# Side work laid beside the heads by a balance of TensorE's and VectorE's time per third of a head

## The chip, the core and the metric

The kernel runs on one core of a Trainium2 chip. The metric is the device time of one execution in microseconds; the kernel was executed three times, and one more execution was profiled.

## What is computed

The input x has 8 batch items of 512 tokens of 128 channels. Two layers are applied in turn; each is a feed-forward part at half weight, an attention, and a feed-forward part at half weight again, each on a layer norm of x and added to x:

```python
x = x + 0.5 * ffn0(norm(x))   # router of 3 layers, top 2 of 8 experts, capacity 80 per expert and item
x = x + attn0(norm(x))        # 16 heads, causal softmax, folded latent projections
x = x + 0.5 * ffn0(norm(x))
x = x + 0.5 * ffn1(norm(x))   # sigmoid(xr Wr) * (relu(xk Wk)^2 Wv), xr and xk mix a token with the one before
x = x + attn1(norm(x))        # 16 heads, mask by blocks of 64
x = x + 0.5 * ffn1(norm(x))
```

The router's softmax gives the two scales of a token. A token's place among the 80 of its expert is the count of tokens ahead of it that chose the same expert; tokens beyond are dropped.

## The kernel before

The kernel sends its own instructions to each engine, in one fixed order per engine, with semaphores between them. After a setup of weights there is one list, the plan, which every engine walks through in the same order.

**Heads.** The 8 items go in pairs, and an attention of one item is an instance: 16 instances of 16 heads, 256 heads in all. Head step n does the row maxima for head n + 8 and the weights for head n. A head is cut into three thirds b (BANKS, line 51): query blocks of 512 columns, of 256 and 128, and of 384. In each third TensorE computes the scores with queries in rows (`by_query`, ps<-krep,qrep), and VectorE adds the mask and takes the maxima (`maxima`, line 1126, ps<-ps,mask and qmax). TensorE then computes the scores again with keys in rows (`by_key`, ps<-qrep,krep), ScalarE takes exponentials (prob, line 905), and GpSimd clears what the mask hides. Each kind of scores has two PSUM banks: `by_query` of a third waits until VectorE has finished the maxima of the third two before it, `by_key` until ScalarE has finished the exponentials of the third two before it. In three of four heads the value matmuls of the four heads before (`weigh`, ps<-prob,vaug) stand in the middle third.

**Side work.** Everything else is made of named steps, each with a part for some engines. A feed-forward of a pair is, per item: `stats`, `apply`, `turn` (layer norm and its transposes), `h1` x4 and `h2` x4 (the router's first two layers, one step per 128 hidden channels), `lg` and `lgt` (logits), then on VectorE `find`, `mark`, `weights`, `pos` (which slot a token has; called the router's tail here), the `send`s of GpSimd that scatter tokens to slots, `fetch` and `xd` (slots read back and transposed). For both items together: `f1` and `f2` (the two layers of an expert, f1 in two halves), `eo`, and per item `comb`, which adds the outcome to x. `dt` builds on VectorE the matrix that comb multiplies with. The second layer's feed-forward is `mix`, `ck`, `cr`, `cv`. `prepare` makes q, k and v of an instance: `stats`, `apply`, `turn`, `q`, `v`, `k`, `spread`, `rep`; the last two write parts of q and k to HBM and read them back, repeated, into qrep and krep, which the instance's first `by_query` waits for.

All steps that fill PSUM share two banks (`claim`, line 1162): the step after next waits until ScalarE or VectorE has read the bank. `NEXT` between two steps asks that the second stands in a later third.

**Planning.** `lay` (line 533) puts a list of steps into a stretch of thirds. It goes on to the next third at each NEXT and whenever the third has TensorE work of `each` or more, in the units of the table SHARE (line 527), and takes the smallest `each` with which the list fits:

```python
                    if step == NEXT or held >= each:
                        at, held = at + 1, 0
                    if step != NEXT:
                        found.append((at, step))
                        held += SHARE.get(step[0], 0)
```

Seven windows of head steps (-8 to 17, 19 to 49, 51 to 81, 83 to 113, 115 to 145, 147 to 177, 179 to 209) hold the feed-forwards of seven pairs. `each` comes out as 1 in four of them (one step with TensorE work in a third) and as 6 in the third, fifth and sixth. Preparations, projections and the last feed-forwards are laid by `lay` as well, in stretches of their own. Within a third, an engine does the scores' part first and then the steps in their order; on TensorE the value matmuls come after the steps.

Of the kernel before, what the change touches and what calls it, by code (L numbers as in the profile page):

```python
# [28 lines left out]
PAIR = 2  # L29
# [34 lines left out]
def macaron(nc, x, dq, uq, dkv, uk, uv, wo0, rw1, rb1, rw2, rb2, rw3, rb3, ew1, eb1, ew2, eb2,  # L64
            wq, bq, wk, bk, wv, bv, wo, bo, att_scale, w_r, w_k, w_v, mu_r, mu_k, out):
    ctx = ExitStack()
    with ctx:
# [454 lines left out]
        def prepare(a):  # L522
# [4 lines left out]
        SHARE = {"h1": 9, "h2": 35, "lg": 10, "xd": 5, "comb": 44, "f2": 11, "ck": 9, "cr": 9, "cv": 9, "q": 9, "k": 9,  # L527
                 "v": 9, "o": 9, "ya": 5, "turn": 5, "f1": 5, "eo": 4}
        MOST = 100
        FIRST, LAST = -LEAD, HEADS + NORM_AT + UNIT  # L530
        ticks = {(n, b): [] for n in range(FIRST, LAST + 1) for b in range(NB)}

        def lay(first, last, steps):
# [16 lines left out]
            for at, step in places(each):  # L550
                at = min(at, count - 1)
                ticks[first + at // NB, at % NB].append(step)

        def ready(a):

# [2 lines left out]
        def needed(a):  # L558

            return NH * a - LEAD  # L560
# [4 lines left out]
        def second(m):  # L565

            return [("fetch", m, 0)] + interleave([NEXT, NEXT] + arrived(m, 0), experts_norm(m, 1) + router(m, 1))

        def ahead(m):
# [13 lines left out]
        MARGIN = 6  # L583
        assert NH * 2 - LEAD - MARGIN >= NH - UNIT + TAKE_AT
        lay(FIRST + 4, FIRST + 4 + 4, prepare(1))
        lay(FIRST, needed(2) - MARGIN - 1,
            second(1)[BEHIND:] + ahead(1) + experts(1) + combine(1, 0) + combine(1, 1))

        MIXED = (3, 5, 6, 7)
        for k, m in enumerate((2, 3, 4, 5, 6, 7), 1):  # L590
            r = MIXED.index(m) if m in MIXED else None
            steps = second(m) + ahead(m) + experts(m) + combine(m, 0)
            if r is None:
                steps += combine(m, 1)
            else:
                steps += interleave(mixing(r, 0), combine(m, 1) + mixing(r, 1))
            lay(needed(PAIR * k) - MARGIN + 1, needed(PAIR * (k + 1)) - MARGIN - 1, steps)
        for a in range(INSTANCES):
            if layer_of(a) == 0:
                ticks[ready(a), 0].append(("add", a))  # L600
# [7 lines left out]
        def last_mixing(r, s):  # L608

            return mixing(r, s) + [("store", PAIR * (r % PAIRS) + s)]  # L610

        lay(needed(INSTANCES - PAIR) - MARGIN + 3, ready(INSTANCES - PAIR - 1) + 3, last_mixing(4, 0) + last_mixing(4, 1))
        lay(ready(INSTANCES - PAIR - 1) + 4, ready(INSTANCES - PAIR) - 1,
            last_mixing(5, 0) + last_mixing(5, 1) + last_mixing(6, 0) + last_mixing(6, 1))
        for s in range(PAIR):
            a = INSTANCES - PAIR + s
            lay(ready(a) + 3, min(ready(a) + NH - 1, LAST), last_mixing(2 * PAIRS - 1, s))

        plan = [(None, 0, [step for step in prologue if step != NEXT])] + [(*at, steps) for at, steps in sorted(ticks.items())]

# [789 lines left out]
```

## Time and profile before

| what | value |
| --- | --- |
| three runs, median (lowest to highest) | 1547.34 us (1545.16 to 1548.03) |
| profiled execution | 1545.28 us |
| its span, first to last instruction | 1543.5 us |
| mean granted TensorE clock | 0.924 of full |
| TensorE matmuls busy | 1325.0 us |
| VectorE busy | 930.4 us |
| ScalarE busy | 711.6 us |
| GpSimd busy | 561.5 us |

A busy engine isn't one at its peak: TensorE's matmuls are pipelined, and their ends are modelled. The engines are called PE (matmuls), PEld (TensorE's weight loads), DVE (VectorE), ACT (ScalarE), POOL (GpSimd) and SP in the rows.

### The profile page before, as it was taken

How to read it: one execution, taken by the hardware profiler on the slowest of the kernel's cores; microseconds unless marked ns; L12 is line 12 of the kernel's file. 1: busy time of each engine (PE TensorE's matmuls, PEld its weight loads, DVE VectorE, ACT ScalarE, POOL GpSimd, SP SyncE). 2: the span in 40 equal slices, each digit the busy share in tenths (PEclk: the TensorE clock that was granted, in tenths of full speed). 3: DMA queues.
4: the chain of work that ended last, by engine and by line, in shares of the span. 5: the costliest groups of instructions: out<-in, count | busy, mean ns of one | idle time of the engine just before them, and what ended most of it. 6: DMA issues, size and time to landing. Idle time of an engine off the chain costs nothing.

```text
span 1543.5 us, 25566 instructions
## 1 busy us (share of the span) xinstructions
PE 1325.0 (86%) x8280; PEld 746.9 (48%) x8280; DVE 930.4 (60%) x3688; ACT 711.6 (46%) x1491; POOL 561.5 (36%) x1287
## 2 busy tenths in 40 slices
PE   1878869999999989899999989799889798887885
PEld 1336534744475447544574347444655365443442
DVE  6113255775577556755756556854767477786772
ACT  1222224554455444444545444554546364555553
POOL 1122123443354335334434334434434333344331
PEclk9988878998999999899999999999999899988888
DMA  7000112111021102020212102020211112022000
GB/s 222 19 26 6 44 51 64 39 61 35 24 79 38 58 14 90 7 85 8 61 40 62 36 22 79 11 83 6 65 35 56 43 31 63 22 77 81 18 16 14
DMA packets 49194, 72.97 MB, mean 47 GB/s; under 512 B 7113, under 2 KB 40796, under 8 KB 44454
## 3 DMA queue, kind: packets, MB, share of 16 engines
q1 hardware_dynamic: 41398, 61.72, 13.2%
q10 hardware_dynamic: 3568, 6.22, 1.3%
q0 software_dynamic: 4096, 3.40, 0.8%
q8 instruction: 67, 1.10, 0.3%
q14 instruction: 65, 0.53, 0.1%
HBM read 51.76 MB, written 24.36 MB: 49 GB/s over the span
## 4 chain that ended last, share of the span: by engine, by line
PE 63%; DVE 22%; issue 5%; DMA 3%; ACT 2%; POOL 2%; SPq 1%; POOLq 0%; DVEq 0%; ACTq 0%
PE ps L1160 58%; DVE ps L1126 7%; DVE xn L974 2%; DVE stats L959 2%; PE ps L1172 2%; DMA krep<-k_out 2%; PE ps L1361 1%; DVE dispt L1089 1%; DVE qmax L1126 1%; DVE mv L962 1%; PE ps L1350 1%; POOL sent L768 1%; DVE x L1100 1%; DMA k_out<-kparts 1%; DVE dispt L1097 1%
## 5 line engine op out<-in xcount | busy, mean ns | idle before, releaser
L1126 DVE CUSTOM_DVE_ANT_0 ps<-ps,mask 128x512 f32<-128x512 f32 (+3 forms) x1024 | 487.7, 509 | 303.0 <-PE ps L1160 299.3
L905 ACT ACTIVATE prob<-ps 128x384 f32<-128x384 f32 (+1 forms) x768 | 396.7, 526 | 377.9 <-PE ps L1160 373.2
L799 POOL TENSOR_SCALAR_AFFINE_SELECT prob<-prob 128x128 f32<-128x128 f32 (+1 forms) x768 | 269.9, 357 | 607.8 <-ACT prob L905 603.7
L1160 PE MATMUL ps<-krep,qrep 96*128 96x512 bf16 (+3 forms) x1024 | 285.8, 321 | 91.6 <-DVE qmax L1126 73.6
L1160 PE MATMUL ps<-qrep,krep 99*128 99x512 bf16 (+3 forms) x1024 | 281.5, 317 | 3.8 <-ACT prob L905 3.1
L1160 PEld LDWEIGHTS ps<-krep,qrep 96*128 96x128 bf16 x1024 | 96.7, 100 | 338.7 <-DVE qmax L1126 207.1
L1160 PE MATMUL ps<-dispt,rw_sb 128*128 128x512 f32 x480 | 218.0, 600 | 2.5 <-ACT dispt L834 2.5
L1160 PE MATMUL ps<-prob,vaug 128*9 128x512 f32 (+3 forms) x2048 | 183.3, 454 | 0.0
L768 POOL DMA_INDIRECT sent<-xn,to_row x128 | 127.8, 998 | 89.7 <-DVE to_row L1027 49.8
L1126 DVE DVE_READ_ACCUMULATOR2_ANT qmax<- 128x1 f32 x1024 | 143.5, 140 | 0.0
L1160 PEld LDWEIGHTS ps<-dispt,rw_sb 128*128 128x128 f32 x480 | 90.3, 192 | 100.9 <-issue 95.2
L834 ACT ACTIVATE work<-ps,bias 128x512 f32<-128x512 f32 x60 | 41.2, 687 | 171.3 <-PE ps L1160 171.3
L761 POOL TENSOR_TENSOR rstd<-veps,half 128x4 f32<-128x4 f32 x48 | 49.0, 1022 | 185.2 <-DVE veps L964 185.2
L1160 PEld LDWEIGHTS ps<-qrep,krep 99*128 99x128 bf16 x1024 | 93.1, 102 | 31.3 <-ACT prob L905 14.0
L1160 PE MATMUL ps<-xd,ew_sb 128*128 128x160 f32 x512 | 92.9, 313 | 4.1 <-DVE xt L1080 2.0
L1160 PEld LDWEIGHTS ps<-xd,ew_sb 128*128 128x128 f32 x512 | 78.5, 196 | 14.1 <-DVE xt L1080 2.8
L1160 PE MATMUL ps<-hx,ew_sb 128*128 128x160 f32 x512 | 82.1, 303 | 2.0 <-ACT hx L854 0.8
L1160 PEld LDWEIGHTS ps<-hx,ew_sb 128*128 128x128 f32 x512 | 74.2, 191 | 10.9 <-issue 5.7
L1160 PE MATMUL ps<-xt,rw_sb 128*128 128x512 f32 x128 | 73.8, 672 | 3.0 <-ACT xt L819 2.8
L1160 PE MATMUL ps<-hx,dispt 128*128 128x128 f32 x640 | 74.2, 275 | 1.5 <-ACT hx L872 1.5
L1160 PEld LDWEIGHTS ps<-hx,dispt 128*128 128x128 f32 x640 | 73.3, 192 | 3.7 <-ACT hx L869 1.9
L1172 PE MATMUL ps<-ident,xn 128*128 128x128 f32 x192 | 40.2, 347 | 32.5 <-DVE xn L974 30.9
(163 smaller groups left out, 1497.9 us busy)
## 6 DMA issues: line engine op xcount, KB each, us to landing
qrep<-q_out SPq DMA_DIRECT2D x96, 192.0 KB
krep<-k_out SPq DMA_DIRECT2D x96, 192.0 KB
q_out<-qparts SPq DMA_DIRECT2D x16, 384.0 KB, 2.5
k_out<-kparts SPq DMA_DIRECT2D x16, 384.0 KB, 2.5
dispt<-sent SPq DMA_DIRECT2D x16, 342.5 KB, 3.2
ew_sb<-L_ffn_eW ACTq DMA_DIRECT2D x1, 2048.0 KB, 13.5
x<-L_attn_x SPq DMA_DIRECT2D x8, 256.0 KB, 5.2
sent<-xn,to_row POOLq DMA_INDIRECT x128
```

The lines of the kernel that those rows point to most:

```text
L761: pool.tensor_tensor(rstd[d][:, :], veps[d][:, :], half[:, :], ALU.pow).then_inc(ln_rstd[d], 1)
L768: pool.indirect_dma_start(out=sent[s], out_offset=bass.IndirectOffsetOnAxis(ap=to_row[s][:, k, t:t + 1], axis=0), in_=rows[s][:, t, :], in ...
L799: pool.affine_select(out=v, in_=v, compare_op=ALU.is_ge, fill=0.0, base=0, pattern=blocks_of + [[1, P]], channel_multiplier=-1).then_inc(c ...
L834: act.activation(dst(m, s)[:, c, :], bank(room(name, m, s, c)), ACT.Relu, bias=bias[:, col + c:col + c + 1]).then_inc(taken[nth[name, m, s ...
L905: act.activation(prob[:, k % PRING, PROB_AT[b]:PROB_TO[b]], bank(B0 + score_bank(k, b), 0, width(b)), ACT.Exp).then_inc(ex, 1)
L959: ins = dve.bn_stats(stats[d][:, t, :], xs[i][:, t, :])
L962: ins = dve.bn_aggr(mv[d][:, t, :], stats[d][:, t, :])
L974: ins = dve.tensor_scalar(xn[d][:, t, :], xs[i][:, t, :], mv[d][:, t, 0:1], rstd[d][:, t:t + 1], ALU.subtract, ALU.mult)
L1089: dve.scalar_tensor_tensor(dst, xdiff[s], bias[:, col:col + 1], xt[s][:, 0:T], ALU.mult, ALU.add).then_inc(mix[s], 1)
L1126: ins = dve.tensor_tensor_reduce(out=v, in0=v, in1=mask[:, T - size:T], scale=1.0, scalar=LOWEST, op0=ALU.add, op1=ALU.max, accum_out=qmax ...
L1160: return pe.matmul(o, left, right, start=start, stop=stop, skip_group_check=True)
L1172: ins = pe.transpose(bank(b, to * P, (to + 1) * P), src[:, t, :], ident[:, :])
```

## The change

The seven windows are planned by a new function, `lay_by_time`, instead of `lay`. It keeps two accounts, one in TensorE's and one in VectorE's time, with a second table, SHARE_DVE, for the latter. Every third pays `third` into each account, less what the heads themselves and already placed steps take there (THIRD_PE, THIRD_DVE, and WEIGH_PE for a middle third with value matmuls). A step that costs TensorE or VectorE time is placed only while that account is above zero; it may take it below, and the debt is carried on, while what is left over isn't. NEXT still asks for a later third. `third` is raised in steps of 0.25 until the list fits; it comes out as 16.25 for the first window, 17.75 for the second and fourth, 21.5 for the third, fifth and sixth, and 18.5 for the seventh. The windows are planned after the other stretches that lie in them, so that their steps are counted; in the plan they stand ahead of those within a third. The steps, their code and the ends of the windows are the same.

```diff
+        SHARE_DVE = {"stats": 14, "apply": 12, "lgt": 8, "find": 7, "mark": 3, "weights": 6, "pos": 12, "xd": 3, "dt": 4, "f1": 2,
+                     "f2": 1, "comb": 7, "q": 7, "k": 7, "mix": 23, "cv": 14, "add": 7, "o": 14}
+        THIRD_PE, THIRD_DVE, WEIGH_PE = 6, 8, 9
...
+        late = {}
+
+        def lay_by_time(first, last, steps):
+
+            count = NB * (last + 1 - first)
+
+            def places(third):
+                at, least, found = -1, 0, []
+                room_pe = room_dve = 0
+                for step in steps:
+                    if step == NEXT:
+                        least = max(least, at) + 1
+                        continue
+                    pe, dve = SHARE.get(step[0], 0), SHARE_DVE.get(step[0], 0)
+                    while at < least or (pe and room_pe <= 0) or (dve and room_dve <= 0):
+                        at += 1
+                        if at >= count:
+                            return None
+                        n, b = first + at // NB, at % NB
+                        beside = ticks.get((n, b), ())
+                        gain = third - THIRD_PE - (WEIGH_PE if b == 1 and n >= UNIT and n % UNIT < NB else 0)
+                        gain -= sum(SHARE.get(other[0], 0) for other in beside)
+                        room_pe = min(room_pe + gain, max(gain, 0))
+                        gain = third - THIRD_DVE - sum(SHARE_DVE.get(other[0], 0) for other in beside)
+                        room_dve = min(room_dve + gain, max(gain, 0))
+                    least = max(least, at)
+                    found.append((at, step))
+                    room_pe -= pe
+                    room_dve -= dve
+                return found
+
+            third = 8
+            while places(third) is None:
+                third += 0.25
+                assert third < MOST
+            for at, step in places(third):
+                late.setdefault((first + at // NB, at % NB), []).append(step)
...
-        lay(FIRST, needed(2) - MARGIN - 1,
-            second(1)[BEHIND:] + ahead(1) + experts(1) + combine(1, 0) + combine(1, 1))
...
-            lay(needed(PAIR * k) - MARGIN + 1, needed(PAIR * (k + 1)) - MARGIN - 1, steps)
...
+        lay_by_time(FIRST, needed(2) - MARGIN - 1,
+            second(1)[BEHIND:] + ahead(1) + experts(1) + combine(1, 0) + combine(1, 1))
...
+            lay_by_time(needed(PAIR * k) - MARGIN + 1, needed(PAIR * (k + 1)) - MARGIN - 1, steps)
...
+        for at, steps in late.items():
+            ticks[at] = steps + ticks[at]
```

Three places show what moves. The first is TensorE's queue in window 2, at the second router (item 0 of pair 3): krep,qrep are scores with queries in rows, qrep,krep with keys in rows, rw2_sb is h2, vaug the value matmuls. Before:

```order
L1160 MATMUL ps<-krep,qrep 128x512
L1160 MATMUL ps<-qrep,krep 128x512
L1160 MATMUL ps<-dispt0,rw2_sb 128x512 x4
L1160 MATMUL ps<-krep,qrep 128x256
L1160 MATMUL ps<-krep,qrep 128x128
L1160 MATMUL ps<-qrep,krep 128x256
L1160 MATMUL ps<-qrep,krep 128x128
L1160 MATMUL ps<-dispt0,rw2_sb 128x512 x4
L1160 MATMUL ps<-krep,qrep 128x384
L1160 MATMUL ps<-qrep,krep 128x384
L1160 MATMUL ps<-dispt0,rw2_sb 128x512 x4
```

The same router's h2 on TensorE in the changed kernel:

```order
L1205 MATMUL ps<-dispt0,rw2_sb 128x512 x4
L1205 MATMUL ps<-krep,qrep 128x256
L1205 MATMUL ps<-krep,qrep 128x128
L1205 MATMUL ps<-qrep,krep 128x256
L1205 MATMUL ps<-qrep,krep 128x128
L1205 MATMUL ps<-prob,vaug1 9x256 x4
L1205 MATMUL ps<-prob,vaug1 9x128 x4
L1205 MATMUL ps<-krep,qrep 128x384
L1205 MATMUL ps<-qrep,krep 128x384
L1205 MATMUL ps<-krep,qrep 128x512
L1205 MATMUL ps<-qrep,krep 128x512
L1205 MATMUL ps<-dispt0,rw2_sb 128x512 x4
```

Each third of before has an h2 step; now two thirds without a side step stand between one h2 and the next here.

The second place is VectorE's queue at the preparation of instance 3 (stats2, mv2, veps2 and xn2 are its layer norm, qmax the maxima; topi0, topf0, sel0 and chosen0 belong to the router's tail). Before:

```order
L997 MAX_INDEX topi0<-top0,logit0 128x8 x4
L999 CAST topf0<-topi0 128x32
L959 BN_STATS stats2<-x3 128x6 x4
L962 BN_AGGR mv2<-stats2 128x2 x4
L964 TENSOR_SCALAR veps2<-mv2 128x4
L1126 ISA ps,qmax<-ps,mask 128x256
L1126 ISA qmax 128x1
L1126 ISA ps,qmax<-ps,mask 128x128
L1126 ISA qmax 128x1
L1003 TENSOR_TENSOR sel0<-expert_no,topf0 128x32 x2
L1006 TENSOR_TENSOR chosen0<-sel0 128x32
L1126 ISA ps,qmax<-ps,mask 128x384
```

The same statistics in VectorE's queue of the changed kernel:

```order
L1171 ISA ps,qmax<-ps,mask 128x512
L1171 ISA qmax 128x1
L1004 BN_STATS stats2<-x3 128x6 x4
L1007 BN_AGGR mv2<-stats2 128x2 x4
L1009 TENSOR_SCALAR veps2<-mv2 128x4
L1171 ISA ps,qmax<-ps,mask 128x256
L1171 ISA qmax 128x1
L1171 ISA ps,qmax<-ps,mask 128x128
L1171 ISA qmax 128x1
L1171 ISA ps,qmax<-ps,mask 128x384
L1171 ISA qmax 128x1
L1019 TENSOR_SCALAR xn2<-x3,mv2,rstd2 128x128 x4
```

The router's tail of that item has left this place; TensorE does the first of the item's h2 steps in the same third as the statistics.

The third place is TensorE's queue in window 3, among the experts (ew1_sb is f1, two matmuls of four for each half; ew2_sb is f2). Before:

```order
L1160 MATMUL ps<-krep,qrep 128x512
L1160 MATMUL ps<-qrep,krep 128x512
L1160 MATMUL ps<-hx,ew2_sb 128x160 x4
L1160 MATMUL ps<-krep,qrep 128x256
L1160 MATMUL ps<-krep,qrep 128x128
L1160 MATMUL ps<-qrep,krep 128x256
L1160 MATMUL ps<-qrep,krep 128x128
L1160 MATMUL ps<-xd,ew1_sb 128x160 x4
L1160 MATMUL ps<-prob,vaug0 9x384 x4
L1160 MATMUL ps<-krep,qrep 128x384
L1160 MATMUL ps<-qrep,krep 128x384
L1160 MATMUL ps<-hx,ew2_sb 128x160 x4
```

The experts of window 3 on TensorE in the changed kernel:

```order
L1205 MATMUL ps<-krep,qrep 128x384
L1205 MATMUL ps<-qrep,krep 128x384
L1205 MATMUL ps<-xd,ew1_sb 128x160 x4
L1205 MATMUL ps<-hx,ew2_sb 128x160 x4
L1205 MATMUL ps<-krep,qrep 128x512
L1205 MATMUL ps<-qrep,krep 128x512
L1205 MATMUL ps<-xd,ew1_sb 128x160 x4
L1205 MATMUL ps<-krep,qrep 128x256
L1205 MATMUL ps<-krep,qrep 128x128
L1205 MATMUL ps<-qrep,krep 128x256
L1205 MATMUL ps<-qrep,krep 128x128
L1205 MATMUL ps<-hx,ew2_sb 128x160 x4
```

Before, f1 and f2 stand in different thirds with score matmuls between them; now both halves of f1 and the f2 of the expert before stand next to each other in some thirds.

## Rows read from the trace of the kernel before

**Rows 1.** The page, parts 1 and 4: busy time by engine, chain that ended last.
```profile
PE 1325.0 (86%) x8280; PEld 746.9 (48%) x8280; DVE 930.4 (60%) x3688; ACT 711.6 (46%) x1491; POOL 561.5 (36%) x1287
PE 63%; DVE 22%; issue 5%; DMA 3%; ACT 2%; POOL 2%; SPq 1%; POOLq 0%; DVEq 0%; ACTq 0%
```

**Rows 2.** Busy time in the planned stretch: PE, PEld, DVE, ACT, POOL, clock, DMA.
```profile
198.30:1331.40 1133.10, 1028.79 (x6691) 590.08 (x6692) 728.20 (x2972) 561.10 (x1178) 447.39 (x1034) 0.94 0.15 45
```

**Rows 3.** Waits, same stretch: who waited for whom, us, times, longest.
```profile
DVE ps L1126 <- PE ps L1160: 273.5, 230, 15.2
...
PEld ps L1160 <- DVE qmax L1126: 167.9, 208, 3.3
...
PE ps L1160 <- DVE qmax L1126: 59.9, 58, 2.5
```

**Rows 4.** Timeline beside h2, window 3: start, length, engine, what, idle before it.
```profile
509.50 3.60 PE L1160 MATMUL ps<-dispt,rw_sb 128*128 128x512 f32 x8
509.54 0.57 DVE L1126 CUSTOM_DVE_ANT_0 ps<-ps,mask 128x384 f32<-128x384 f32 x1 [3.08 <-PE ps L1160]
```

**Rows 5.** Busy time in four short stretches, columns as in rows 2.
```profile
246.50:259.80 13.30, 10.52 (x68) 5.45 (x67) 10.96 (x61) 7.72 (x16) 6.09 (x15) 0.81 0.13 32
...
361.10:378.20 17.10, 14.19 (x97) 6.63 (x93) 12.92 (x71) 6.88 (x16) 7.24 (x18) 0.70 0.02 7
403.60:421.30 17.70, 15.45 (x103) 8.16 (x102) 13.76 (x75) 9.58 (x20) 7.17 (x15) 0.81 0.10 23
471.50:480.00 8.50, 8.25 (x72) 3.46 (x71) 7.67 (x31) 5.65 (x12) 3.90 (x14) 1.00 0.00 0
```

**Rows 6.** Timeline of thirds without side work, end of window 2: TensorE's weight loads.
```profile
473.23 0.10 PEld L1160 LDWEIGHTS ps<-krep,qrep 96*128 96x128 bf16 x1 [0.41 <-DVE qmax L1126]
...
474.47 0.10 PEld L1160 LDWEIGHTS ps<-krep,qrep 96*128 96x128 bf16 x1 [0.43 <-DVE qmax L1126]
```

**Rows 7.** Waits of TensorE's weight loads, 471.5 to 480.0 us.
```profile
PEld ps L1160 <- DVE qmax L1126: 2.3, 5, 0.9
```

**Rows 8.** Timeline of VectorE, preparation of instance 3 within the router's tail.
```profile
410.07 0.87 DVE L959 BATCH_NORM_STATS2 stats<-x 128x6 f32<-128x128 f32 x4
410.98 0.38 DVE L962 BATCH_NORM_AGGREGATE mv<-stats 128x2 f32<-128x6 f32 x4
411.39 0.17 DVE L964 TENSOR_SCALAR veps<-mv 128x4 f32<-128x4 f32 x1
...
412.96 1.20 DVE L974 TENSOR_SCALAR xn<-x,mv,rstd 128x128 f32<-128x128 f32 x4
```

**Rows 9.** Timeline of TensorE before the heads: xd,ew_sb is f1, hx,ew_sb f2, hx,dispt comb.
```profile
129.80 4.74 PE L1160 MATMUL ps<-xd,ew_sb 128*128 128x160 f32 x16 [0.84 <-ACT xd L819]
...
146.89 1.46 PE L1160 MATMUL ps<-xd,ew_sb 128*128 128x160 f32 x8
148.46 1.32 PE L1160 MATMUL ps<-hx,ew_sb 128*128 128x160 f32 x8
149.62 1.45 PE L1160 MATMUL ps<-xd,ew_sb 128*128 128x160 f32 x8
...
156.53 9.17 PE L1160 MATMUL ps<-hx,dispt 128*128 128x128 f32 x80 [0.58 <-ACT hx L872]
```

**Rows 10.** Timeline at the first matmuls of instances 3 and 7, and an exponential.
```profile
435.52 0.49 ACT L905 ACTIVATE prob<-ps 128x384 f32<-128x384 f32 x1 [0.26 <-PE ps L1160]
...
438.32 0.39 PE L1160 MATMUL ps<-krep,qrep 96*128 96x512 bf16 x1 [1.37 <-DMA krep<-k_out]
...
774.53 0.39 PE L1160 MATMUL ps<-krep,qrep 96*128 96x512 bf16 x1 [2.41 <-DMA krep<-k_out]
```

**Rows 11.** The chain of work, 420 to 445 us: start, length, what.
```profile
419.47 0.76 DVE xn L1080
...
431.80 6.48 DMA krep<-k_out
```

More of the change, by code:

```diff
@@ L585, in macaron @@
         lay(FIRST + 4, FIRST + 4 + 4, prepare(1))
-        lay(FIRST, needed(2) - MARGIN - 1,
-            second(1)[BEHIND:] + ahead(1) + experts(1) + combine(1, 0) + combine(1, 1))
[L589 to L596, printed above, removed]
-            lay(needed(PAIR * k) - MARGIN + 1, needed(PAIR * (k + 1)) - MARGIN - 1, steps)
         for a in range(INSTANCES):
@@ L610, in last_mixing @@
             return mixing(r, s) + [("store", PAIR * (r % PAIRS) + s)]
+        lay_by_time(FIRST, needed(2) - MARGIN - 1,
+            second(1)[BEHIND:] + ahead(1) + experts(1) + combine(1, 0) + combine(1, 1))
+        MIXED = (3, 5, 6, 7)
+        for k, m in enumerate((2, 3, 4, 5, 6, 7), 1):
+            r = MIXED.index(m) if m in MIXED else None
+            steps = second(m) + ahead(m) + experts(m) + combine(m, 0)
+            if r is None:
+                steps += combine(m, 1)
+            else:
+                steps += interleave(mixing(r, 0), combine(m, 1) + mixing(r, 1))
+            lay_by_time(needed(PAIR * k) - MARGIN + 1, needed(PAIR * (k + 1)) - MARGIN - 1, steps)
         lay(needed(INSTANCES - PAIR) - MARGIN + 3, ready(INSTANCES - PAIR - 1) + 3, last_mixing(4, 0) + last_mixing(4, 1))
```

## The prediction

> **What bounds the kernel now.** I read the page first, then one table of stretches, then the waits of the planned part, and last the timeline at the places that the plan changes.
>
> TensorE is busy for 86% of the span and VectorE for 60%, and the chain of work that ended last is 63% TensorE and 22% VectorE [rows 1]. So both hold the end, in turns. The seven windows that are planned anew run from 198.3 us (first matmul of head 0) to 1331.4 us (head loop step 210): 1133.1 us, with 1028.8 us of busy TensorE and a mean granted clock of 0.94 [rows 2]. The other 410.4 us, prologue and last block, are issued as before. In the 1133.1 us TensorE waited 59.9 us for the row maxima (qmax) in front of matmuls, and its weight loads 167.9 us, which lie partly under running matmuls; VectorE's maxima waited 273.5 us for TensorE [rows 3]. Each engine waits for the other, at different times: that is what a balance per third could use. 59.9 us is also the most that it could take away.
>
> The two extremes are these. Beside a step of h2, the router's second layer, eight matmul records last 3.60 us, and VectorE's next maximum has waited 3.08 us when it starts [rows 4]. In a run of thirds without side work, 471.5 to 480.0 us, VectorE is busy for 7.67 of 8.50 us [rows 5], and TensorE's loads wait for qmax, 0.41 to 0.43 us at a time [rows 6]; there VectorE is the bound, at full clock.
>
> **The change, part by part.** No instruction is added or removed: both plans issue the same steps. h2 no longer fills neighbouring thirds but every second or third one, the expert steps f1 and f2 come in twos and threes within a third, and the preparation of instances 3 and 7 moves from the router's tail to h2.
>
> *Runs without side work.* At the ends of windows 1, 2 and 4 eleven thirds stand bare (that of window 2 is in [rows 5]; the plan gives the others the same steps). TensorE's loads wait 2.3 us for qmax in such a run [rows 7]; a load's wait lies partly under the matmul before it, so I put the loss at 1.1 us a run, about half. Between h2's the maxima have 3.6 us to catch up, so the wait goes: 3 x 1.1 = 3.3 us. Windows 3, 5, 6 and 7 also get bare thirds between h2's; there I take the same price, 4 x 1.1 = 4.4 us, with bounds 0 and 4 x 2.3 = 9.2 us.
>
> *Preparation of instances 3 and 7.* Now its statistics (0.87 + 0.38 + 0.17 us) and its normalisation (1.20 us) stand in the router's tail, where VectorE is late already [rows 8]: that stretch, from 403.6 us, takes 17.7 us at a clock of 0.81 [rows 5]. After the change they stand beside h2, where VectorE is idle. 2.6 us less on VectorE's path, at two places: 5.2 us, which is also the upper bound; the lower is 0, if VectorE's path there isn't the one that ends. What is late next there is the transfer of krep, below.
>
> *The tail in window 1.* 246.5 to 259.8 us is 13.3 us with 10.96 us of VectorE and a clock of 0.81 [rows 5]. The new order puts thirds of this stretch between h2's and the tail later, among thirds with the value matmuls of the first instance. I take 4 us, bounds 0 and 6, about half of VectorE's 10.96 us, since the tail itself must still be done.
>
> *Router tails elsewhere.* Statistics, positions and marks depend on each other through ScalarE, GpSimd and TensorE, and the same NEXT marks keep them apart. The stretch from 361.1 us takes 17.1 us with 12.92 us of VectorE and a clock of 0.70 [rows 5]; it is issued in the same order, with nearly the same neighbours. I take 0, and this is why I don't take the greater part of the 59.9 us; what it could give is the third rival's.
>
> *Bunched expert steps.* Only two PSUM banks take side work. Before the heads, where nothing lies between the steps, two f1 and one f2 show the price: f1 starts at 146.89, f2 at 148.46, the next f1 at 149.62 us [rows 9]. Eight matmuls of one shape take 1.16 us in the second case and 1.57 in the first, so f2 waits 0.41 us for an evacuation. The new plan has 15 such threes within one third (1, 1, 4, 1, 4, 4, 0 by window), the old one none. 15 x 0.41 = 6.2 us; where VectorE is the later engine in that third it costs nothing, so I take 4, bounds 0 and 6.2. **A rule against the change:** the Trainium skill, "Perfetto Trace Analysis", section "Matmuls", says that independent groups of matmuls should rotate through PSUM banks, so that one group's evacuation overlaps the next group's matmuls. The steps do rotate, through two banks; by the rule the threes would be free and the sum 4 us lower, and the row's 0.41 us shows that two banks aren't enough for three steps without other matmuls between them.
>
> *First f1 right behind xd, comb right behind eo.* Each window has the first f1 in the third of the last xd. Before the heads this wait is 0.84 us [rows 9]. At these places TensorE is ahead of VectorE, at the end of a router's tail, so I take a third of 7 x 0.84, 2 us, bounds 0 and 5.9. The combination waits 0.58 us for the last eo [rows 9]; the score matmuls that used to cover it, with the value matmuls, become fewer: 7 x 0.5 = 3.5 us, bounds 0 and 4.1.
>
> *krep for instances 3 and 7.* Two thirds wait for this transfer now, 1.37 and 2.41 us [rows 10]. From the residue of q (419.47 us) to the matmul (438.32 us) the way is 18.85 us [rows 10, 11] of GpSimd, two transfers and issue time, which the plan doesn't touch. The cover shrinks: eight f1 halves (0.58 each, half of 1.16) and three f2 (1.16), 8.1 us, give way to one h2 (3.60) and two short router steps (1 to 2 us). Of these 2.4 to 3.5 us some is won back, since VectorE's work right behind the preparation holds TensorE longer. I take 1.5 us each, 3 us, bounds 0 and 7.
>
> **The sum.** Gains 3.3 + 4.4 + 5.2 + 4.0 = 16.9 us; costs 4 + 2 + 3.5 + 3 = 12.5 us. Net 4.4 us. The profiled execution took 1545.3 us (span 1543.5), 2.0 us less than the median of 1547.3; against it the sum is 1540.9, **1541 us**. Within 0.2%, about 3 us, a measurement of this kernel can't tell a difference from none.
>
> **Rivals.**
> *Bunching costs more than balance gives (slower).* On ScalarE's queue an exponential stands in front of the evacuation. If it does so at about half of the 29 bunched places (15 threes, 7 xd, 7 comb), each costs 0.55 us for the evacuation (the mean of the rows above, weighted by their counts) and 0.25 us for half an exponential of 0.49 us [rows 10]: 29 x 0.8 = 23.2 us, with krep 26.2, less 16.9: 9 us slower, **1554**. It decides from about 0.5 us per place on, all places paying. For it: the 0.41 to 0.84 us were seen with ScalarE idle. Against it: VectorE is late at some of these places anyway.
> *The balance doesn't do what it says (no change).* VectorE's work in a step often waits for TensorE's part of the same step: comb's addition comes after comb, the positions after their matmuls. Two times that add up in a table needn't overlap. If the runs bring nothing (7.7 us less gain) and xd and krep cost half, 9.2 - 10 = -0.8: **1546**.
> *The waits go in earnest (faster).* If half of the 59.9 us of waits for qmax go, less 12.5: 17 us, **1528**. For it: VectorE has 400 us to spare in the planned part [rows 2]. Against it: the tails' order.
> *The clock (slower).* The planned part has 0.94, the run from 471.5 us 1.00 although TensorE waits in it, the stretch from 361.1 us 0.70 [rows 2, 5]. If the h2's apart from each other took 0.02 off the mean, that is 0.02 x 1133 = 23 us, less the 4: **1564**. The Trainium skill, "TensorE: Matmul & The Clock Gate", section "A second HAM failure mode: psum-queue depth-cycling", has this: a TensorE that idles briefly but often between groups swings between its clock levels. The run at 1.00 speaks against it here.
>
> **How the numbers follow.** Forecast 0.36, waits in earnest 0.14, no change 0.22, bunching 0.22, clock 0.06. Faster 0.50, the same 0.22, slower 0.28. With every bound at its end (gains up to 6.9 + 9.2 + 5.2 + 6, no costs; no gains, costs 6.2 + 5.9 + 4.1 + 7) the time is 1518 or 1568; they won't all fall one way. The range holds the forecast, no change, the bunching rival and most of the third one, and leaves out the clock and both outer ends: 1526 to 1556.
>
> **What would show it.** Right: in the planned part VectorE's longest waits shorter, the waits of matmuls for qmax below 59.9 us by 10 to 17; no bare run at full VectorE at the windows' ends; two waits for krep of 3 to 4 us; f2 waiting about 0.4 us for ScalarE in windows 3, 5 and 6. Wrong: the tail of window 1 as long as now; matmul waits for ScalarE's evacuations above 20 us; a mean clock below 0.93 or above 0.95 in the planned part; a wait in the last block that wasn't there.

## The result, and the profile after

| | executions | median us | ratio to before, 95% interval |
| --- | --- | --- | --- |
| before | 4 | 1546.25 | |
| changed | 4 | 1578.51 | 1.0213 (1.0187 to 1.0238) |

The changed kernel is 32 us slower; 1541 was forecast, with 1526 to 1556 as range. The profiled execution has a span of 1576.7 us, 33.2 more than before. The page, parts 1 and 4 [rows 1]:

```profile
PE 1337.7 (85%) x8280; PEld 752.0 (48%) x8280; DVE 933.0 (59%) x3688; ACT 710.3 (45%) x1491; POOL 555.8 (35%) x1287
...
PE 65%; DVE 16%; issue 8%; ACT 4%; DMA 3%; POOL 2%; SPq 0%; POOLq 0%; ACTq 0%; DVEq 0%
```

The planned stretch, as in [rows 2]:

```profile
199.80:1362.50 1162.70, 1040.33 (x6690) 593.80 (x6691) 729.89 (x2971) 560.49 (x1179) 442.25 (x1035) 0.93 0.15 44
```

It grew by 29.6 us: 11.5 us of busy TensorE, for the same work at a clock of 0.93 instead of 0.94, and 18.1 us of idle TensorE. What matmuls waited for, in this stretch after the change:

```profile
PE ps L1205 <- DVE qmax L1171: 49.2, 51, 2.2
PE ps L1277 <- DMA dispt<-sent: 13.6, 3, 9.1
PE ps L1205 <- DMA krep<-k_out: 10.6, 3, 4.3
...
PE ps L1395 <- POOL qmp L835: 7.0, 10, 1.4
PE ps L1205 <- ACT hx L899: 6.2, 20, 0.3
...
PE ps L1205 <- ACT xd L864: 5.5, 7, 1.0
```

and before, beside the 59.9 us for qmax of [rows 3]:

```profile
PE ps L1160 <- DMA krep<-k_out: 7.5, 3, 3.7
PE ps L1350 <- POOL qmp L790: 5.9, 1, 5.9
...
PE ps L1160 <- ACT hx L854: 1.8, 6, 0.3
...
PE ps L1160 <- ACT xd L819: 0.2, 1, 0.2
```

So qmax cost 10.7 us less, krep 3.1 more, the evacuation of f1 (hx), whose bank f2 needs, 4.4 more, f1's own input (xd) 5.3 more. A wait that before didn't have is the largest of the new ones: 13.6 us for dispt<-sent, the `fetch` of the slots. 4.5 us of it stand at heads 41 and 105. The other 9.1 us are in window 7, in the place of the 5.9 us for qmp; there the fetch itself takes 3.2 us, and what is late are GpSimd's eight sends in front of it (1256.5 to 1267.2 us).

VectorE's waits for TensorE have hardly moved, and the weight loads' for qmax are 15.8 us less [rows 3]:

```profile
DVE ps L1171 <- PE ps L1205: 270.2, 218, 15.2
...
PEld ps L1205 <- DVE qmax L1171: 152.1, 197, 2.4
```

Beside an h2 VectorE's next maximum still waits 3.2 us, as in [rows 4]; there is nothing else ahead of it to work on:

```profile
515.32 0.70 DVE L1171 CUSTOM_DVE_ANT_0 ps<-ps,mask 128x512 f32<-128x512 f32 x1 [3.19 <-PE ps L1205]
515.67 3.65 PE L1205 MATMUL ps<-dispt,rw_sb 128*128 128x512 f32 x8
```

Where it was lost, by window (us, and granted clock; a window is taken from the first `by_query` of the preparation in front of it to that of the next). The edits are told below: "krep edits" move the preparations and the transfers of instances 3 and 7, "no threes" lets no third have more than two of f1, f2 and eo, "ends" lets the windows end one head earlier:

| window | before | changed | krep edits | and no threes | and ends | before, early preparation |
| --- | --- | --- | --- | --- | --- | --- |
| 1 | 121.4, 0.88 | 121.7, 0.93 | 121.7, 0.93 | 121.5, 0.93 | 121.4, 0.93 | 119.9, 0.89 |
| 2 | 160.3, 0.95 | 167.1, 0.95 | 157.9, 0.98 | 158.8, 0.98 | 155.8, 1.00 | 158.6, 0.97 |
| 3 | 174.8, 0.95 | 177.3, 0.94 | 178.2, 0.94 | 174.4, 0.95 | 170.8, 0.97 | 173.5, 0.96 |
| 4 | 161.5, 0.96 | 167.9, 0.94 | 160.2, 0.97 | 161.0, 0.96 | 156.6, 0.98 | 159.4, 0.96 |
| 5 | 177.4, 0.95 | 186.0, 0.91 | 181.6, 0.94 | 179.3, 0.94 | 176.8, 0.96 | 177.6, 0.95 |
| 6 | 174.7, 0.96 | 178.5, 0.94 | 178.5, 0.94 | 175.5, 0.94 | 173.8, 0.96 | 175.3, 0.98 |
| 7 | 163.0, 0.93 | 164.2, 0.92 | 167.3, 0.90 | 164.0, 0.94 | 162.6, 0.96 | 162.8, 0.93 |
| ratio | | 1.0213 | 1.0063 | 0.9961 | 0.9899 | 0.9945 |

The lengths are of one execution each, the ratios of all. Window 5 has the same plan in the columns "changed" and "krep edits" and differs by 4.4 us with the clock, so a few us at another clock prove nothing by themselves.

**The late fetch.** In window 2 the chain of work before `xd` (start, length, what) is now this:

```profile
425.31 5.52 DMA sent<-xn,to_row
430.83 0.02 issue
430.84 8.38 DMA dispt<-sent
439.22 0.04 issue
439.27 0.67 PE ps L1277 x4
```

and SP's queue there holds, just ahead of the fetch, the six transfers of `rep` for the second half of instance 3:

```profile
425.63 0.67 SPq L775 DMA_DIRECT2D qrep<-q_out  x1
...
429.13 0.65 SPq L776 DMA_DIRECT2D krep<-k_out  x1
430.84 0.36 SPq L784 DMA_DIRECT2D dispt<-sent  x1
```

Before, the fetch was issued at 409.45 us, 26 us ahead of those transfers, 2.15 us after the last send (407.30 us), and its data had landed after 3.2 us:

```profile
409.45 0.36 SPq L739 DMA_DIRECT2D dispt<-sent  x1
```

The spread h2 had moved the router's tail of item 0 of the next pair from head 34 to head 40. The sends and the fetch of item 1 of this pair are interleaved with that router in the list of steps, so the last two sends and the fetch moved with it, past `rep`. Both the last send, on GpSimd's queue (5.5 us), and the fetch (8.4 us) land late beside the six transfers. The Trainium skill, "DMA: Bandwidth & Descriptors", section "Issuing engines are not separate DMA queues", says that transfers share the same engines whichever queue issues them; the send of GpSimd's queue agrees, with 5.5 us here and at most 2.15 us before. TensorE's two waits in these heads:

```profile
430.29 0.61 PE L1205 MATMUL ps<-krep,qrep 96*128 96x512 bf16 x1 [4.29 <-DMA krep<-k_out]
...
439.27 0.76 PE L1277 MATMUL ps<-ident,dispt 128*128 128x128 f32 x5 [1.94 <-DMA dispt<-sent]
```

### The profile page after: what moved, and what is told of

Same layout as the page of the kernel before. It is cut to its first block, busy times and chain, and to the rows that moved or that the text cites. A ratio compares the mean times of both kernels' runs of the same rounds, so it can differ in the third digit from the quotient of the medians.

```text
span 1576.7 us, 25567 instructions
## 1 busy us (share of the span) xinstructions
PE 1337.7 (85%) x8280; PEld 752.0 (48%) x8280; DVE 933.0 (59%) x3688; ACT 710.3 (45%) x1491; POOL 555.8 (35%) x1287
## 4 chain that ended last, share of the span: by engine, by line
PE 65%; DVE 16%; issue 8%; ACT 4%; DMA 3%; POOL 2%; SPq 0%; POOLq 0%; ACTq 0%; DVEq 0%
PE ps L1205 60%; DVE ps L1171 5%; PE ps L1217 2%; DVE xn L1019 2%; DVE stats L1004 1%; PE ps L1406 1%; DMA dispt<-sent 1%; POOL sent L813 1%; PE ps L1395 1%; ACT prob L950 1%; ACT hx L899 1%; DVE qmax L1171 1%; DVE mv L1007 1%; DVE dispt L1142 1%; DVE dispt L1134 1%
## 5 line engine op out<-in xcount | busy, mean ns | idle before, releaser
L950 ACT ACTIVATE prob<-ps 128x384 f32<-128x384 f32 (+1 forms) x768 | 392.3, 526 | 370.5 <-PE ps L1205 366.3
L844 POOL TENSOR_SCALAR_AFFINE_SELECT prob<-prob 128x128 f32<-128x128 f32 (+1 forms) x768 | 263.3, 348 | 639.3 <-ACT prob L950 633.6
L1205 PE MATMUL ps<-prob,vaug 128*9 128x512 f32 (+3 forms) x2048 | 188.4, 466 | 0.0
## 6 DMA issues: line engine op xcount, KB each, us to landing
dispt<-sent SPq DMA_DIRECT2D x16, 342.5 KB, 3.2
```

The lines of the kernel that those rows point to most:

```text
L844: pool.affine_select(out=v, in_=v, compare_op=ALU.is_ge, fill=0.0, base=0, pattern=blocks_of + [[1, P]], channel_multiplier=-1).then_inc(c ...
L950: act.activation(prob[:, k % PRING, PROB_AT[b]:PROB_TO[b]], bank(B0 + score_bank(k, b), 0, width(b)), ACT.Exp).then_inc(ex, 1)
L1205: return pe.matmul(o, left, right, start=start, stop=stop, skip_group_check=True)
```

## The experiments

Each run was timed against the kernel before on the same chip; the ratio is to it.

**The fetch ahead of the transfers.** `rep` of the second halves of instances 3 and 7 one head later:

```diff
-            ticks[needed(a), 0].append(("rep", a, 1))
+            ticks[needed(a) + (a in (3, 7)), 0].append(("rep", a, 1))
```

> The changed kernel with one edit: the second halves of instances 3 and 7 (rep of half 1, six transfers on SP's queue) stand one head later, so that the fetch of the slots of pairs 2 and 4, item 1, goes ahead of them. Nothing else in the plan moves. Theory 'transfers': the fetch lands late (8.4 us against 3.2) because the six transfers stand in front of it; then the waits of TensorE for dispt<-sent at heads 41 and 105 (13.6 us in all, 9.1 of it in window 7, which this leaves) go, and with them the clock falls behind: 6 to 9 us faster than the changed kernel, ratio to the kernel before about 1.015 to 1.017. Rival 'the thirds between fetch and xd are simply too short': the wait gets 1 us shorter at most, ratio 1.020 to 1.022.

Ratio 1.0141 (1.0119 to 1.0163). The fetch lands after 3.2 us again, the waits for dispt<-sent fall to 9.2 us, all in window 7. By the ratios that is 11 us for 4.4 us of waits, more than the theory had; the rest is clock, as the heads below show.

**The preparation earlier.** That of instances 3 and 7 one head:

```diff
-            lay(needed(a) - MARGIN, needed(a) - MARGIN + 2, prepare(a))
+            early = 1 if a in (3, 7) else 0
+            lay(needed(a) - MARGIN - early, needed(a) - MARGIN + 2 - early, prepare(a))
```

> The changed kernel with one edit: the preparations of instances 3 and 7 stand one head earlier. Theory 'the cover of krep is too short': the two waits of TensorE for krep, 4.3 and 2.7 us beyond their thirds, go, and so do the clock falls behind them (2 to 3 us at each): 6 to 12 us faster than the changed kernel, ratio 1.013 to 1.017. The fetch at heads 40 and 104 stays behind the six transfers, so its wait stays. Rival 'the transfer isn't limited by its start' (the queue or GpSimd's residues are late in any case): no change, ratio 1.020 to 1.022.

Ratio 1.0191 (1.0169 to 1.0214): the expected gain didn't come. In the planned stretch the wait for krep is gone at heads 40 and 104, and the one for the fetch took its place (20.8 us instead of 13.6):

```profile
PE ps L1278 <- DMA dispt<-sent: 20.8, 3, 9.3
...
PE ps L1206 <- DMA krep<-k_out: 3.6, 1, 3.6
```

**Both.**

> The changed kernel with both edits at instances 3 and 7: their preparation one head earlier, and their second halves one head later, so that the fetch meets no transfer of krep in its queue. Theory 'one queue': the waits for krep and for dispt<-sent at heads 40 to 41 and 104 to 105 are one thing, as the earlier preparation alone took 7.1 us off the waits for krep and put 7.2 us on those for dispt<-sent; with both edits both go: matmuls' waits for dispt<-sent 9 us (window 7 alone), for krep below 2 us in the seven windows, 12 to 16 us faster than the changed kernel, ratio 1.009 to 1.013. Rival 'the waits move on again', to xd's evacuation or the router's tail: ratio 1.014 or more, no better than the fetch ahead alone.

Ratio 1.0063 (1.0042 to 1.0084), better than expected. The heads 39 to 42 and 103 to 106 show why; the changed kernel first, columns as in [rows 2], then with both edits:

```profile
421.80:448.00 26.20, 18.75 (x129) 10.60 (x128) 14.54 (x72) 10.36 (x24) 7.50 (x21) 0.80 0.34 95
767.90:793.10 25.20, 18.83 (x129) 10.68 (x128) 14.51 (x72) 10.38 (x24) 7.34 (x20) 0.80 0.35 101
```

```profile
422.10:439.10 17.00, 15.12 (x129) 9.02 (x128) 14.03 (x72) 10.06 (x23) 7.40 (x20) 1.00 0.29 85
760.40:777.40 17.00, 15.09 (x128) 8.98 (x127) 13.95 (x72) 10.08 (x24) 7.20 (x20) 1.00 0.31 90
```

The same matmuls, 17.4 us less at the two places, of which 7.4 us is TensorE's own busy time: the granted clock falls behind the waits, 0.80 with them and 1.00 without. The Trainium skill, "TensorE: Matmul & The Clock Gate", section "HAM oscillation — how this bites in real kernels", has a wait for DMA that throttles the engine; this trace agrees.

**The old plan in windows 2 and 4 alone,** step for step:

```diff
+            if k in (1, 3):
+                lay(needed(PAIR * k) - MARGIN + 1, needed(PAIR * (k + 1)) - MARGIN - 1, steps)
+            else:
+                lay_by_time(needed(PAIR * k) - MARGIN + 1, needed(PAIR * (k + 1)) - MARGIN - 1, steps)
```

> The changed kernel with the plan of before in windows 2 and 4 (step for step), and the new plan in the other five. The profile of the change puts 13.2 of its 29.6 us in windows 2 and 4. Theory 'the transfers of instances 3 and 7 are the greater part, as their waits also lower the clock': 15 to 20 us faster than the change, ratio 1.008 to 1.012, and the rest is the threes and xd in windows 3, 5 and 6. Rival 'the loss is spread over all windows': 6 to 10 us faster, ratio 1.014 to 1.018.

Ratio 1.0070 (1.0043 to 1.0097): 22 of the 33 us are lost in the two windows with the late fetch, a little more than expected; 11 us stay in the others. The 22 us hold all that is new in these windows, not the transfers alone.

**No threes,** first without the krep edits:

```diff
+                    small = step[0] in ("f1", "f2", "eo")
-                    while at < least or (pe and room_pe <= 0) or (dve and room_dve <= 0):
-                        at += 1
+                    while at < least or (pe and room_pe <= 0) or (dve and room_dve <= 0) or (small and taken == 2):
+                        at, taken = at + 1, 0
...
+                    taken += small
```

> The changed kernel with one edit: at most two of the steps f1, f2 and eo in a third; the preparations and transfers of instances 3 and 7 stay as in the change. Theory 'bunching and transfers add up': this edit takes off what it took off beside the other two edits, 11 us by the profiles (of which 3 us in window 7 and none by threes there), so 6 to 10 us in windows 3, 5 and 6: ratio 1.014 to 1.018, and the waits for dispt<-sent and krep stay. Rival 'it paid only once the transfers were out of the way': ratio 1.019 or more.

Ratio 1.0114 (1.0095 to 1.0133), 15 us faster than the change, more than expected. By the profile windows 3, 5 and 6 are 3.4, 8.0 and 2.8 us shorter (window 5 at a clock of 0.94 instead of 0.91), and window 7, whose plan is the same, 0.1 us. With the krep edits:

> The changed kernel with both edits at instances 3 and 7, and at most two of the steps f1, f2 and eo in a third (third 18 and 22.5 to 22.75 instead of 17.75 and 21.5). Theory 'bunching costs what the trace shows': the waits of matmuls for f2's and eo's input (hx), 6.2 us in the seven windows, fall to 3 or less: 2 to 4 us faster than both edits alone. Rival 'these waits lie on a path where VectorE is late anyway': no difference.

Ratio 0.9961 (0.9939 to 0.9982): faster than the kernel before, and 16 us faster than without this edit, where the theory had 2 to 4, so the two add up. In windows 3, 5 and 6, with 4 of the 15 threes each, 3.8, 2.3 and 3.0 us went by the table, about 0.76 us for each of the twelve if all of it is put down to them. That isn't shown: the edit also raises `third` there (22.5 and 22.75 for 21.5), which moves other steps. The waits for hx alone fell from 6.2 us to 0.6. A three of window 3 with the krep edits alone, TensorE:

```profile
589.17 1.25 PE L1206 MATMUL ps<-xd,ew_sb 128*128 128x160 f32 x8
590.74 1.32 PE L1206 MATMUL ps<-hx,ew_sb 128*128 128x160 f32 x8 [0.32 <-ACT hx L900]
```

f2 starts 1.57 us behind f1's start, the figure of [rows 9]. The rest of the 16 us isn't shown to be at the threes: window 7, which has none and the same plan, is 3.3 us shorter at a clock of 0.94 instead of 0.90, and the profiled execution of this kernel is the longest of its twelve, 4.4 us above their median.

**h2 together again,** in the last kernel (krep edits, no threes), in all windows, and then in all but 2 and 4:

```diff
+                    together = step[0] == "h2" and first not in (19, 83)
+                    if together and any(t == at and s[0] == "h2" for t, s in found):
+                        least = at + 1
-                    while at < least or (pe and room_pe <= 0) or ...
+                    while at < least or (pe and room_pe <= 0 and not together) or ...
```

> The changed kernel with both edits at instances 3 and 7 and no threes, and the four h2 steps of a router in neighbouring thirds again, as before the change, followed by the bare thirds that then stood between them; everything else stays at its place. Theory of the forecast, 'bare thirds cost in runs, and h2 between them lets VectorE catch up': 0.3 us more for each bare third that loses its h2, 36 of them, so 8 to 12 us slower than without this edit, ratio 1.001 to 1.004. Rival 'VectorE can be only two thirds behind or ahead, since the scores have two PSUM banks, so an h2 gives no credit that is worth anything': within 3 us of the kernel without this edit in windows 3, 5, 6 and 7, ratio 0.994 to 0.998; in windows 2 and 4 the preparation loses two h2 of its cover, which shows as a wait for krep of up to 5 us each. Rival 'h2 apart pull the clock down': faster, with a higher granted clock.

Ratio 1.0085 (1.0055 to 1.0115), slower than either theory had it: the waits for krep are back in windows 2 and 4 (7.6 us in the planned stretch instead of 3.5), which are 3.5 and 4.6 us longer. Since this mixed two things, the second form:

> As the kernel with both edits at instances 3 and 7 and no threes (0.9961), but with a router's four h2 steps in neighbouring thirds again in windows 1, 3, 5, 6 and 7; windows 2 and 4 stay as in that kernel, so no wait for krep comes back (in window 5 the lighter account, 22.25 for 22.5, also shifts some later steps). Theory 'h2 apart brings what the forecast had for bare thirds between h2': 4 to 8 us slower than that kernel, ratio 0.9985 to 1.002. Rival 'no credit beyond two thirds': windows 3 and 6 within 1 us of it in the profile, ratio 0.994 to 0.998. If the ratio is 1.001 or more while the profile's windows are alike, the clock makes the difference, and then h2 together is what lowers it.

Ratio 0.9985 (0.9969 to 1.0001), at the edge between the two theories; the interval overlaps that of the run with h2 apart, so the ratio doesn't decide. The profile does: windows 1, 3, 6 and 7 take 121.4, 174.3, 176.1 and 164.8 us, with h2 apart 121.5, 174.4, 175.5 and 164.0. The h2 set apart is worth 1.2 us in these four, far from 0.3 us for each bare third. Nor does it lower the clock: the median of the executions' mean clocks is 0.934 with h2 apart and 0.932 together.

**Parts of the planner.** Debts not carried (the two accounts begin anew in each third):

```diff
-                        room_pe = min(room_pe + gain, max(gain, 0))
+                        room_pe = gain
...
-                        room_dve = min(room_dve + gain, max(gain, 0))
+                        room_dve = gain
```

> The changed kernel with one part undone: debts aren't carried, each third's accounts begin anew (third 11.25 in windows 1, 2 and 4, 15.25 in the others), so h2 steps stand in every second third, the router's tail of item 1 comes two heads earlier and the fetch ahead of the six transfers. Both accounts are still used. Theory 'debts make it slow' (they leave bare, short thirds between dependent steps, so that transfers and router tails lose their cover): 15 to 30 us faster than the changed kernel, ratio 1.002 to 1.012. Rival 'the accounts themselves make it slow, as they bunch small steps into two PSUM banks': ratio 1.018 or more.

Ratio 1.0129 (1.0108 to 1.0149): 13 us faster, between both theories. Windows 5 to 7 are as before (177.9, 176.2, 162.3 us); windows 2 and 4 take 172.1 and 171.6 us, where the fetch now stands between the two `rep`s and TensorE waits 16.2 us for it at two places. With the krep edits:

> The changed kernel without carried debts and with both edits at instances 3 and 7. Without debts alone, windows 5 to 7 took as long as before (+0.4, +1.5, -0.7 us) and windows 2 and 4 11.8 and 10.1 us longer, the fetch waiting 7.7 us there behind the krep transfers. Theory 'transfers and debts': what is left of the loss in windows 2 and 4 is under 3 us each, so the kernel is within 4 us of the kernel before, ratio 1.000 to 1.004. Rival 'the accounts alone cost in windows 2 and 4': 5 us or more stay in each, ratio 1.007 to 1.010.

Ratio 1.0048 (1.0028 to 1.0069), between the two again: windows 2 and 4 keep 5.0 and 5.6 us, 6.7 us of them waits for the fetch. Inconclusive on debts as such: without them the plan also has no third with three of f1 and f2 (with the krep edits 0.9 us of waits for hx), and the first two heads behind windows 2 to 7 take 54.8 us there, in the changed kernel 70.6, so these runs can't separate a debt from the threes and the ends that come with it. VectorE's account left out, with krep edits and no threes:

```diff
-                    pe, dve = SHARE.get(step[0], 0), SHARE_DVE.get(step[0], 0)
+                    pe, dve = SHARE.get(step[0], 0), 0
```

> The changed kernel with both edits at instances 3 and 7 and no threes, and with TensorE's account alone: VectorE's cost of a step counts nothing. The plans of windows 2 and 4 stay as they are; in the other five, steps of VectorE (tails, dt, mix, layer norms) come closer together. Theory of the change, 'VectorE's account keeps its work apart': the waits of matmuls for qmax and of VectorE's chains grow, 5 to 12 us slower than with both accounts, ratio 0.999 to 1.004. Rival 'the order and the NEXT marks keep it apart anyway': within 3 us, ratio 0.994 to 0.998.

Ratio 1.0012 (0.9998 to 1.0027), against 0.9961 with it: the second account is worth some 8 us of timed executions. The profiles don't show where: windows 3, 5 and 7 are 5.8 us longer without it, but window 4, whose plan is the same, is 2.4 us shorter, and the whole span is 1544.9 against 1546.6 us. So the cause stays open.

**The windows' ends.** `count` two heads less:

```diff
-            count = NB * (last + 1 - first)
+            count = NB * (last + 1 - first) - 6
```

> The changed kernel with one edit: each window's side work ends two heads earlier, so that the last comb or cv doesn't run into the next preparation; the thirds in front become fuller (third 16.75, 19, 24.25, 19, 24.25, 24.25, 19.5). In windows 2 and 4 the fetch also comes ahead of the six transfers. Theory 'window ends': in the first two heads of the next preparation TensorE's stalls shrink from about 6 to 4 us at six places, with fewer clock falls; together with the fetch, 8 to 16 us faster than the changed kernel, ratio 1.011 to 1.016. Rival 'what is taken from the ends is paid in the denser thirds': within 3 us of the changed kernel.

Ratio 1.0128 (1.0104 to 1.0152), as expected by the theory. But the fetch ahead of the transfers, which this edit brings too, had given 1.0141 alone, so the ratio doesn't show the ends; the stretches do. In the changed kernel a `comb` stands in the last third of window 2. Behind it the maxima are late, and TensorE waits 1.49 us for them:

```profile
484.16 4.63 PE L1205 MATMUL ps<-hx,dispt 128*128 128x128 f32 x40
...
492.35 0.39 PE L1205 MATMUL ps<-krep,qrep 96*128 96x512 bf16 x1 [1.49 <-DVE qmax L1171]
```

The granted clock is 1.00 up to 492 us and 0.50 from 493 to 499 us. The first two heads of the six preparations that follow windows 2 to 7, sums of the six stretches, before, changed (with the first of the six) and with this edit:

```profile
sum 61.80, PE 47.66 PEld 23.95 DVE 57.06 ACT 33.65 POOL 25.90; mean PE 7.94 PEld 3.99 DVE 9.51 ACT 5.61 POOL 4.32
```

```profile
488.60:500.00 11.40, 9.36 (x44) 5.21 (x43) 10.16 (x44) 5.05 (x10) 4.29 (x9) 0.70 0.01 2
...
sum 70.60, PE 56.54 PEld 31.08 DVE 61.91 ACT 31.08 POOL 25.69; mean PE 9.42 PEld 5.18 DVE 10.32 ACT 5.18 POOL 4.28
```

```profile
sum 59.70, PE 48.41 PEld 24.34 DVE 55.38 ACT 33.41 POOL 25.95; mean PE 8.07 PEld 4.06 DVE 9.23 ACT 5.57 POOL 4.32
```

The change lost 8.8 us there; TensorE was busy 8.9 us longer, at a clock of 0.70 to 0.72. So a third edit beside the krep edits and no threes, the ends two heads or one head earlier:

> The changed kernel with both edits at instances 3 and 7, no threes (0.9961 without more), and windows that end two heads earlier. Theory 'three places of loss that add': the first two heads of the next preparations fall from 67.9 us at six places to about 60, and the windows keep the rest: 5 to 8 us faster than without the last edit, ratio 0.991 to 0.993, faster than the old plan with an early preparation (0.9945). Rival 'the shorter windows pay it back', as third rises to 19 and 26.25 and more steps meet in a third: ratio 0.995 or more.

> The same with windows that end one head earlier instead of two (third 18.25 and 23.75). Between the two: ratio 0.992 to 0.995 if the ends are a loss of their own, 0.995 or more if not.

Ratios 0.9996 (0.9982 to 1.0009) and **0.9899** (0.9878 to 0.9921). Both take 58.5 us in those heads. With two heads windows 3, 5 and 6 take 176.7, 181.9 and 178.0 us (`third` 26.25), 2.3 to 2.6 us more than without the last edit; with one head (`third` 23.75) they take 1.7 to 3.6 us less. So the rival held for two heads and not for one; that the denser thirds are the reason is argued, as other steps move too. One head earlier is the fastest kernel of the study, 1534.44 us. Its window 2:

```profile
319.50:475.30 155.80, 144.77 (x977) 81.75 (x975) 101.22 (x422) 81.38 (x170) 65.75 (x157) 1.00 0.16 49
```

**The early preparation in the kernel before,** alone and with one NEXT more between mix and ck:

> The kernel before with one edit: the preparations of instances 3 and 7 one head earlier. It has waits for krep of 1.37 and 2.41 us there, and its fetch stands six heads ahead of the transfers. If krep's cover is worth in it what it is in the changed kernel: 2 to 5 us faster than before, ratio 0.997 to 0.9985. If the preparation loses as much where it now stands (in the router's first layers), no difference.

> The kernel before with the preparations of instances 3 and 7 one head earlier, and with one third more between mix and ck in the windows that hold the second layer's feed-forward. The first alone measured 0.9945. Theory: ck waits 3.2 to 3.4 us for mix at four places of the kernel before; the third between takes 1 to 2 us off each, less what the fuller thirds in windows 3, 5 and 6 cost (each 9 instead of 6): 0 to 6 us faster than with the first edit alone, ratio 0.991 to 0.995. Rival 'the fuller thirds cost as much': ratio 0.995 or more.

Ratio 0.9945 (0.9925 to 0.9965) alone, more than expected, and 0.9974 (0.9964 to 0.9985) with the NEXT, where the rival held: windows 3, 5 and 6, with thirds of 9 instead of 6, are 3.7, 1.3 and 5.3 us longer by the profile than with the first edit alone.

## Why the prediction was wrong

*The step that failed* is "Router tails elsewhere", at 0, since it is "issued in the same order, with nearly the same neighbours". On SP's queue the neighbours aren't the same. The fetch moved six heads, past the transfers of `rep`, at two places. The fetch ahead of the transfers gives back 11 us by itself (1.0213 to 1.0141). Its waits, those for krep and the clock behind them cost 17.4 us in eight heads, and 23 us in timed executions (1.0213 to 1.0063). No rival had it.

The forecast's signs didn't see it either: the waits for qmax fell by 10.7 us, krep's waits were 4.3 and 2.7 us and f2's 0.3, much as it had them for being right, and the kernel was slower.

*krep* was right in its size (3.1 us of waits against 3 us). It and the fetch are one queue: the earlier preparation alone gave 3 us, and with the fetch out of the way 12 us (1.0141 to 1.0063), as each wait is paid again in the clock. But the old plan gains 8.5 us by the same edit (0.9945), so what the change added to krep's price is about 3.5 us, near the term and within the noise.

*Bunched steps* were mis-sized. The 0.41 us of the row was near for f2's waits (20 for hx in the trace, about 0.3 us each, 6.2 us in all and 4.4 more than before, against a term of 4), but the edit that forbids the threes gives 15 to 16 us; only the waits are shown to be at the threes, and what else it changes is open. The rival for them (1554) had an exponential on ScalarE's queue in front of the evacuation, at 0.8 us a place; in a three an exponential can stand there (window 3 of the kernel with the krep edits), but f2 waits 0.32 us, so its price isn't there. Two steps in one third, which rotate through the two banks, run nearly without such a wait (0.6 us in all without threes), so the rule of the Trainium skill, "Perfetto Trace Analysis", section "Matmuls", holds for twos and not for threes here. *xd to f1* was 5.3 us against 2; *eo to comb* was 0.9 us more (waits for eo's hx, 0.9 us before and 1.8 after) against 3.5.

*Runs without side work* and *the tail in window 1*, 11.7 us of gains, didn't come. Window 1 takes 121.7 us, before 121.4, and setting h2 apart was worth 1.2 us in four windows. The matmuls' waits for qmax did fall by 10.7 us, as the forecast said they would, but that was no gain: without the late transfers and the threes they are 59.0 us again and the planned stretch is 1134.5 us, before it was 1133.1. That they fall because VectorE catches up while TensorE stands elsewhere is argued; it fits that they are 52.7 us with the krep edits alone. `by_query` waits for the maxima of two thirds before, so an h2 gives VectorE nothing to work ahead on: beside it VectorE waits 3.2 us, as ever. A debt in the account is paid by bare thirds, but a credit of VectorE's can't be kept for longer than two thirds.

*The preparation of instances 3 and 7*, 5.2 us, doesn't show either: with the krep edits windows 2 and 4 are 3.7 us shorter than before, no more than the two waits for krep that go (3.8 us [rows 10]). No run tests its place alone, as the early preparation in the old plan leaves the router's tail too.

*Window ends*: the sum had the bare thirds there as a gain of 3.3 us, and the heads behind them, which lost 8.8 us, not at all. *The clock* rival had the direction and the wrong cause: the loss at the lower level, estimated as span times one minus the mean clock, rose from 117 (1543.5 x 0.076) to 129 us (1576.7 x 0.082), behind the waits at the transfers and the windows' ends, not between h2's. The Trainium skill, "TensorE: Matmul & The Clock Gate", section "A second HAM failure mode: psum-queue depth-cycling", describes brief idling between groups; here the h2 set apart ran at no lower clock (0.934 against 0.932).

Added up as an estimate, fetch 11, krep 3.5, threes 15 and ends 8.8 us are 38 us of losses against 33 by the ratio, so the balance itself gives some 5 us. Clear of these places it measured 0.9899 against 0.9945 for the old plan with the early preparation, 7 us; but that is the fastest of several variants of the new plan, and the old plan had no such choice.

## What to carry to other kernels

When a planner moves steps, follow each moved step on every queue it issues to, DMA queues first: what it now stands behind there counts, not its neighbours on the compute engines. Price a wait of TensorE at more than its length where the clock falls behind it. And a balance of two engines' time is worth only what the buffers between them can hold: here, with two banks, an h2 in each third or in every second or third one differed by 1.2 us in four windows.

## What the runs showed of the hardware that was not expected

The clock decided more than the waits. The fastest kernel has nearly as much wait for qmax (56.3 us) as the kernel before and no fewer instructions, but 1010 us of busy TensorE in the planned stretch (sum of its seven windows) against 1028.8, with a mean clock of 0.938 over the span against 0.924. A transfer of 342.5 KB landed in 3.2 us alone and in 7.4 to 8.4 us behind the six of 192 KB (six fetches, in windows 2 and 4 of three kernels).
